# A fused two-attention, scan and expert block: four loads regrouped, one input tile requested earlier

## The diff under test

The output weights and the output gain of the first attention get a semaphore of their own (`ld_wo`) and are issued later, behind the scan's B and C weights; the score bias gets its own semaphore (`ld_bias`) and stays in its place. Tile 1 of the input is loaded just ahead of the output weights, inside `load_weights`, by `load_x(1, ahead=True)`, which keeps its wait for `xn` of tile 0; the call in iteration 1 does nothing any more. TensorE waits for `ld_wo` ahead of the first output product, VectorE ahead of its first multiplication by the gain. GpSimd waits for `ld_bias` ahead of the fold. VectorE's wait for the folded bias moves from the end of `setup_a` to the first two additions of the bias to scores.

```diff
--- before.py
+++ after.py
@@ -445,6 +445,7 @@
 
 
         ld_const, ld_a, ld_b, ld_mlp, ld_c = sem("ld_const"), sem("ld_a"), sem("ld_b"), sem("ld_mlp"), sem("ld_c")
+        ld_bias, ld_wo = sem("ld_bias"), sem("ld_wo")
         n_ld = {}
 
         def load(eng, s, dst, src):
@@ -523,9 +524,7 @@
                     part = slice(b * S, (b + 1) * S)
                     table = ins["fside_16xSxS_0"].rearrange("h i j -> i h j")
                     for n in range(1 + b):
-                        load(sp, ld_a, A.bias[part, n:H:1 + b, :], table[:, b - n:H:1 + b, :])
-                load(sp, ld_a, A.wo[:, :, :], ins["L0_cond_Wo"].rearrange("(k p) n -> p k n", p=P))
-                load(sp, ld_a, A.g_out[:, :], rows(ins["L0_cond_g_out"]))
+                        load(sp, ld_bias, A.bias[part, n:H:1 + b, :], table[:, b - n:H:1 + b, :])
 
                 load(sp, ld_b, norm_w[:, :], col(ins["L0_attn_norm_w"]))
                 for k in range(KD):
@@ -536,6 +535,9 @@
                     load(sp, ld_b, w_a_staged[k], ins["L0_attn_A_proj_w"][k * P:(k + 1) * P, :])
                 load(sp, ld_b, w_bc_staged[:, :, 0:NST], ins["L0_attn_B_proj_w"].rearrange("(k p) n -> p k n", p=P))
                 load(sp, ld_b, w_bc_staged[:, :, NST:], ins["L0_attn_C_proj_w"].rearrange("(k p) n -> p k n", p=P))
+                load_x(1, ahead=True)
+                load(sp, ld_wo, A.wo[:, :, :], ins["L0_cond_Wo"].rearrange("(k p) n -> p k n", p=P))
+                load(sp, ld_wo, A.g_out[:, :], rows(ins["L0_cond_g_out"]))
                 load(sp, ld_b, w_out[:, :, :], ins["L0_attn_out_proj_w"].rearrange("(k p) n -> p k n", p=P))
                 sp.wait_ge(zeroed, 1)
                 for row in (0, 32):
@@ -586,8 +588,8 @@
                         sp.dma_start(C.bias[b * S:(b + 1) * S, n:H:1 + b, :], skewed[:, b - n:H:1 + b, :])\
                           .then_inc(mlp_dma, 16)
 
-            def load_x(t):
-                if isinstance(t, int) and t == 0:
+            def load_x(t, ahead=False):
+                if t == 0 or (t == 1 and not ahead):
                     return
                 sp.wait_ge(*A.dve.at("xn", t - 1))
                 sp.dma_start(A.xin[:, :], xt_dram[t]).then_inc(x_loaded.sem, 16)
@@ -734,6 +736,8 @@
                 def W(t):
                     pe.wait_ge(*banks.free(f"{s}.W", t))
                     pe.wait_ge(*act.at("O11", t))
+                    if s == "a" and t == 0:
+                        pe.wait_ge(ld_wo, n_ld[ld_wo.name])
                     for hp in range(HP):
                         mm = pe.matmul(bank("W")[:, 0:D], X.OT[:, hp, :], X.wo[:, hp, :],
                                        start=hp == 0, stop=hp == HP - 1)
@@ -1245,6 +1249,8 @@
                         dve.wait_ge(*p.at("W", t - 1))
                         src = banks[f"{s}.S{half}"][:, :].rearrange("p (h j) -> p h j", h=8)
                         if s == "a":
+                            if t == 0:
+                                dve.wait_ge(A.bias_folded, 2)
                             dve.tensor_tensor(X.prob[:, heads, :], src, X.bias[:, heads, :], ALU.add)\
                                .then_inc(d.done(f"S{half}"), 1)
                         else:
@@ -1299,6 +1305,8 @@
                                       ALU.subtract, ALU.mult).then_inc(d.done("cn"), 1)
                     if s == "a":
                         dve.wait_ge(*d.at("cn", t))
+                        if t == 0:
+                            dve.wait_ge(ld_wo, n_ld[ld_wo.name])
                         dve.tensor_tensor(X.c[:, :], X.cn[:, :], X.g_out[:, :], ALU.mult).then_inc(d.done("c"), 1)
 
                 return {"st": st, "xn": xn, "K": K, "V": V, "ks": ks, "qs": qs, "S0": scores(0),
@@ -1488,7 +1496,6 @@
                 setup_weights(A, prep_a, float(DH) ** -0.5)
                 dve.tensor_copy(sums[:, :], sums_staged).then_inc(prep_a, 1)
                 dve.wait_ge(prep_a, 1)
-                dve.wait_ge(A.bias_folded, 2)
 
             def setup_b():
                 dve.wait_ge(ld_b, n_ld[ld_b.name])
@@ -1668,6 +1675,7 @@
             def setup_a():
                 pool.wait_ge(ld_const, n_ld[ld_const.name])
                 pool.wait_ge(ld_a, n_ld[ld_a.name])
+                pool.wait_ge(ld_bias, n_ld[ld_bias.name])
                 fold_bias(A)
                 pool.wait_ge(prep_a, 1)
 
```

## The program it belongs to

```
c1 = attention(x)        16 heads of 64, one shared key/value head, a null key/value,
                         score bias table (16, 64, 64) and null bias, causal, key mask,
                         softmax, @ Wo, layer norm with gain g_out
s  = c1 + scan(rmsnorm(c1)) @ out_proj      gated recurrence with 16 states and 512 channels
x1 = x + s
c2 = attention(x1)       l2-normalized queries and keys, bias from a small MLP over distances
out = x1 + expert(c2)    argmax over 8 experts, 256x256 each
```

## Baseline

| | |
|---|---|
| runs | 1700.55, 1702.59, 1709.38 us, median 1702.59 |
| profiled execution | 1701.75 us, its span 1700.0 us |
| busy, share of the span | PE 1536.8 us (90%), DVE 1144.8 (67%), ACT 1027.5 (60%), POOL 878.0 (52%) |
| DMA | 25.83 MB in the data queue; busy share 0.8 in the first of 40 slices, 0.1 to 0.2 in the next two, 0.0 after |
| first 106 us | PE busy 29.89 us, DVE 50.90 us |
| 106 to 1590 us | PE busy 1434.23 of 1484 us |

### Its profile

The page is one execution under the profiler, slowest core; times in us unless marked ns, Lnnn a source line. Parts: engine busy times, 40 slices in busy tenths (PEclk is TensorE's granted clock), DMA queues, the critical chain, the costliest instruction groups (busy, mean ns, idle before and its releaser), DMA issues.

```text
span 1700.0 us, 33584 instructions
## 1 busy us (share of the span) xinstructions
PE 1536.8 (90%) x11855; PEld 1215.1 (71%) x11855; DVE 1144.8 (67%) x2632; ACT 1027.5 (60%) x2423; POOL 878.0 (52%) x552
## 2 busy tenths in 40 slices
PE   1447899999999999999999999999999999999875
PEld 1335677787777777787787777787777777777653
DVE  2554677677777777776777777767677677766443
ACT  0225667666666666766666667766666666676431
POOL 1114565555555566555555566555555556655431
PEclk9658999999999999999999999999999999999986
DMA  8120000000000000000000000000000000000000
GB/s 232 53 32 1 8 11 11 8 11 11 11 11 11 4 11 11 8 11 11 11 11 11 4 11 11 11 8 11 11 11 11 8 7 11 11 5 8 8 4 7
DMA packets 40362, 27.98 MB, mean 16 GB/s; under 512 B 19826, under 2 KB 38402, under 8 KB 40196
## 3 DMA queue, kind: packets, MB, share of 16 engines
q1 hardware_dynamic: 40196, 25.83, 5.8%
HBM read 21.10 MB, written 4.71 MB: 15 GB/s over the span
## 4 chain that ended last, share of the span: by engine, by line
PE 77%; DVE 6%; ACT 6%; issue 5%; POOL 2%; POOLq 0%; DVEq 0%; SPq 0%; DMA 0%; ACTq 0%
PE bank L676 13%; PE bank L738 13%; PE bank L704 7%; PE bank L630 7%; PE bank L632 7%; PE bank L631 7%; PE bank L839 3%; DVE u L1378 2%; PE bank L717 2%; PE bank L660 2%; ACT c_qT L990 2%; PE bank L807 2%; PE bank L644 1%; PE bank L832 1%; PE bank L655 1%
## 5 line engine op out<-in xcount | busy, mean ns | idle before, releaser
L1645 POOL TENSOR_TENSOR y<-y,u 128x512 f32<-128x512 f32 x128 | 165.4, 1292 | 57.2 <-DVE u L1378 35.5
L1637 POOL TENSOR_TENSOR u<-xe,Ef 128x512 f32<-128x512 f32 x96 | 128.2, 1350 | 94.3 <-ACT Ef L1106 94.2
L1630 POOL TENSOR_TENSOR y<-xe,d_row 128x512 f32<-128x512 f32 x32 | 40.7, 1273 | 241.7 <-DVE xe L1325 185.5
L1106 ACT ACTIVATE Ef<-bank 64x512 f32<-64x512 f32 x256 | 150.8, 589 | 4.8
L1606 POOL TENSOR_TENSOR a_prob<-a_prob,a_mask 128x1024 f32<-128x1024 f32 x32 | 75.6, 2363 | 139.3 <-DVE a_prob L1248 139.3
L676 PEld LDWEIGHTS bank<-a_xnT,a_wq 128*128 128x128 f32 x1024 | 123.9, 194 | 15.4 <-ACT Ef L1106 12.9
L676 PE MATMUL bank<-a_xnT,a_wq 128*128 128x128 f32 x1024 | 130.1, 281 | 1.7 <-ACT Ef L1106 1.7
L1597 POOL TENSOR_TENSOR c_prob<-c_prob,c_bias 128x1024 f32<-128x1024 f32 x32 | 75.8, 2369 | 102.0 <-DVE c_prob L1252 102.0
L924 ACT ACTIVATE c_rstd_l<-c_mv,eps 128x1 f32<-128x1 f32 x64 | 18.9, 295 | 177.7 <-DVE c_mv L1188 177.7
L738 PE MATMUL bank<-c_wo,c_prob 128*128 128x256 f32 x512 | 121.1, 391 | 4.9 <-ACT c_prob L1000 4.8
L676 PE MATMUL bank<-c_xnT,c_wq 128*128 128x128 f32 x1024 | 124.5, 280 | 0.0
(11 more groups left out here) (289 smaller groups left out, 4365.3 us busy)
## 6 DMA issues: line engine op xcount, KB each, us to landing
a_xin<-in_x SPq DMA_DIRECT2D x32, 128.0 KB, 2.8
xres<-in_x SPq DMA_DIRECT2D x32, 128.0 KB, 2.6
out<-acc SPq DMA_DIRECT2D x32, 128.0 KB, 1.7
a_wq<-in_L_cond_Wq SPq DMA_DIRECT2D x1, 1024.0 KB, 5.9
a_wo<-in_L_cond_Wo SPq DMA_DIRECT2D x1, 1024.0 KB, 6.7
c_wq<-in_L_cond_Wq SPq DMA_DIRECT2D x1, 1024.0 KB
c_wo<-in_L_cond_Wout SPq DMA_DIRECT2D x1, 1024.0 KB
u<-in_L_ffn_expert_w SPq DMA_DIRECT2D x3, 256.0 KB, 4.5
```

Source lines behind the costliest of these rows:

```text
L1106: act.activation(Ef[l][seq, :], src, ACT.Exp, scale=-1.0).then_inc(a.done(f"E{l}{b}"), 1)
L1637: pool.tensor_tensor(u[l][:, :], xi[:, :], (E0u if l == 0 else Ef[l])[:, :], ALU.mult)\
L1645: pool.tensor_tensor(y[:, :], y[:, :], tm[l][:, :], ALU.add).then_inc(g.done(f"y{l}"), 1)
```

## On the chip

Faster: a run takes 1.2% less time than it did.

The changed kernel took 1683.23 us (median of 6 runs, 1674.46 to 1687.59), the kernel before, timed beside it, 1702.74 (6 runs, 1696.62 to 1709.38). The ratio is 0.9875, its 95% interval 0.984 to 0.991. A second series gave 1682.08 against 1700.98 and a ratio of 0.9908 (0.9877 to 0.9938). Both intervals hold 1685.4 / 1701.75 = 0.9904. The profiled execution took 1684.54 us with a span of 1682.7, against 1701.75 and 1700.0: 17.2 less.

The account below looks back on a forecast made before the run. TensorE was taken to bound the steady tiles, so only two start-up waits, at 19.49 and 42.33 us, could yield time. 14.45 + 1.9 = 16.35 us saved from 1701.75 gave 1685.4, stated as 1685.7, range 1680.5 to 1691.

Parts of the forecast that it names:

- The first group lands at 12.3: Start-up: the remaining `ld_a` loads end with the null bias, so VectorE starts at 12.3 instead of 19.49, 7.2 us earlier.
- The fold catches the scaling and holds it to 19.6; statistics at 19.9 to 20.0: Start-up: GpSimd's two bias folds hold VectorE's weight scaling until 19.6; statistics at 19.9 to 20.0 against 26.31, 6.35 us saved.
- rival in which the folds miss: Start-up: the folds do not hold VectorE's scaling; scores at 24.7 to 26.4, total 1681 to 1682.5 us; chance 0.12.
- The query copy decides, not the tile: Start-up: keys by 27.3, ScalarE's query copy ends at 29.1; first scores at 29.25 against 43.71, 14.45 us saved.
- The clock is kept: 3.04 us for scores and queries: TensorE's first scores and second queries run at 2.4 GHz, 3.04 us instead of 4.95, 1.9 us more saved.
- SP's stall is hidden: SP waits 4.3 us at tile 1; weights issued at most 4.7 us later, still 6.5 and 5.1 us to spare.
- Sum 16.35: Whole kernel: 14.45 us from earlier first scores plus 1.9 us from TensorE's clock, 16.35 us saved.
- narrow forecast: Whole kernel: the time lies between 1683.5 and 1687.3 us, around 1685.7; chance 0.68.
- Less than hoped: Start-up rival: the first group lands late, up to 16, or the clock falls between; 1687.3 to 1690.2 us; chance 0.14.
- Hidden anyway: Rival: a later landing, as the second attention's group at VectorE, takes over and cancels the gain; 1702 us; chance 0.03.
- Slower: Steady-stretch rival: the tile interval grows, about 1.1 us a tile from TensorE's clock falling; 1720 us; chance 0.03.
- the range covers the scatter with a microsecond beyond: Whole kernel: 1680.5 to 1691 us takes in the first three cases and a microsecond beyond for scatter between runs.

Follow-up runs that it names:

- folds behind: The changed kernel with GpSimd's folds of the score bias waiting until VectorE's scaling and `sums` cast are done; 1679.19 us, ratio 0.9867; the second time 1686.47 us.
- regrouping alone: The changed kernel with input tile 1 loaded at its old place, behind the weights; 1702.66 us, ratio 0.9996.
- tile further back: The changed kernel with the load of tile 1 moved behind the weights of the position MLP; 1690.09 us, ratio 0.9939.
- smaller first group: The changed kernel with gain, query and key/value weights in their own group and null-bias copies behind tile 0's normalization; 1679.79 us, ratio 0.9879.
- tile alone: The kernel before with only the load of tile 1 moved, behind the scan's C weights, load groups as before; 1690.93 us, ratio 0.9933.
- bias in the group: The changed kernel with the score bias counted on `ld_a`, in the first group, again; 1687.02 us, ratio 0.9915.
- tile forward: The smaller first group version with tile 1's load moved forward, behind the four loads of the scan's input weights; 1677.89 us, ratio 0.9864.

## Afterwards

### Why the prediction was right

- *The first group lands at 12.3.* VectorE's first copy started at 12.85. SP's issues came 0.2 later and the null bias took 4.2 instead of 3.9.
- *The fold catches the scaling and holds it to 19.6; statistics at 19.9 to 20.0.* 19.69, and 19.50 the second time. The version with the folds behind shows that this cost 3.5 us, or 3.8 counted from VectorE's first copy. The rival in which the folds miss did occur, in other kernels whose code is the same up to there: half of it in regrouping alone (VectorE's start 12.78, statistics 17.5), all of it with the tile further back (12.03 and 15.1). A few tenths of a microsecond decide it, as the rival said. I had it at 0.12; in the four profiles with this stretch of code the folds caught both scalings twice, one once, none once. 0.12 was too low, and that both profiles of the changed kernel fell on my side is luck as well.
- *The query copy decides, not the tile.* The keys were ready at 25.9, the copy at 29.4, first scores at 29.57 (predicted 29.25). 14.14 us saved against 14.45. Two small errors partly cancel in it: the statistics came 0.3 us earlier than predicted, and from there to the end of the copy it took 9.7 us instead of 9.15, since the first queries took 3.78 us and not the 3.20 of the earlier trace rows (8.9 us in the second profile, with 2.92).
- *The clock is kept: 3.04 us for scores and queries.* 29.57 to 32.65, 3.08. The two versions in which TensorE idled for over 10 us (regrouping alone, tile further back) had 1.97 and 1.98 for the first scores, the smaller first group with a gap of 2.3 us had 1.49, all those with a gap of 0.8 us had 1.09. The column's 1.00 around the first queries was not what they ran at, as I had argued: the same 16 matmuls took 2.56 to 3.78 us in the profiles.
- *SP's stall is hidden.* It waited until 21.52 and the weights were issued by 41.8 (predicted 42.8). VectorE waited for neither group. The two new waits for `ld_wo` cost nothing either: the output products started at 53.92, right behind the products before them (52.87 and 1.12 long), and the multiplication by the gain at 91.75, right behind the instruction that makes its input.
- *Sum 16.35.* At the mark 16.0 and 17.1 in two profiles, mean 16.5; by medians 19.5 and 18.9. This is the one place where the numbers part: the medians lie 3.5 and 1.8 us further down than the mark. The medians, 1683.23 and 1682.08, even lie just below the narrow forecast of 1683.5 to 1687.3, towards the 1681 to 1682.5 of the rival with the folds missed. By time alone the two cases can't be told apart; the profiles tell them apart. For the other versions the median moved further than the mark by 1.2 (tile alone), 1.3 (bias in the group), 4.6 (folds behind), 2.8 (tile further back), 1.1 (smaller group) and 0.1 us (tile forward), for regrouping alone by 0.2, and for the folds behind, the second time, by 3.9 less. With tails that scatter by nearly 12 us and four to twelve runs each, I can't tell a small second gain behind the start-up from chance; that stays open.
- *The other rivals.* Less than hoped: the first group did not land late, and the clock did not fall between. Hidden anyway: the regrouping is hidden until the tile is moved, but nothing hid the two together. Slower: the interval of the stores did not change.

What failed in the working is the claim that the range covers the scatter with a microsecond beyond: single executions of the changed kernel ran from 1674.46 to 1694.7. The three runs shown of the kernel before already spread over 8.8 us. The median held; the source of the scatter, the clock in the last tiles, was not in my account.

### What to carry to other kernels

Two waits in a row on one engine don't add: the first is worth nothing until the second is gone, so look, for each wait removed, at what the same engine waits for next, and price them together. A load that an engine needs early should be issued when its buffer comes free, with little ahead of it in the queue; here moving it back by 15 SP issues cost 8 us, and in the version with the smaller first group moving it forward by 6 gained nearly 4 at the mark. Where the scatter between executions sits at the end, compare profiles by a mark ahead of it.

### What the runs showed of the hardware

- A GpSimd tensor_tensor on 128x1024 holds more VectorE instructions than I had assumed. The normalization `a_xn` (128x256, two scalars per partition) takes 0.41 us by itself and took 0.93 (regrouping alone), 0.69 (tile further back) and 0.89 (folds behind, both times) beside a fold, ending within 0.2 us of the fold's end. I had counted it as free. This goes with the Trainium skill, page SBUF — State Buffer, section "SBUF: two separate sides", where a VectorE instruction in a two-port mode waits for the whole GpSimd instruction; which mode `a_xn` runs in no run here shows.
- GpSimd is slowed too. The first fold took 2.36 us in the earlier trace rows and 2.37 with the bias in the group, where it began 0.6 us ahead of the end of an `a_wq` scaling; where that scaling had ended or had at most 0.2 us left it took 1.90 to 1.97.
- The landing of one and the same 128 KB load went from 2.1 us (busy share of the DMA engines just ahead of its issue 0.15 in the changed kernel, 0.02 with the bias in the group, 0.00 with tile 1 ahead alone) over 3.5 to 4.9 us (0.83 and more, the kernel before and regrouping alone among them) to 6.9 us (1.08, behind the MLP's weights). Which of the loads ahead makes the difference between 4.9 and 6.9 no run tells.
- An issue on SP into a full queue can take long: `a_g_out` took 0.58 us in the changed kernel, 2.59 with the smaller first group, 2.62 with the tile further forward and 3.54 with it further back.
